# Eight-core perceiver kernel: order of the latent attention's first pairs, and the first four queries rotated from four banks

### What is the reference?

```python
q_hk = (hidden_q @ Wq.T).reshape(Bv, Sv, H, K)             # H=16, K=128
q_big = jnp.einsum('bshk,hkq->bshq', q_hk, w_kc_q)         # 384 wide
q_big = _apply_rope(q_big, sin_q[None, :, None, :], cos_q[None, :, None, :])
kv_r = _apply_rope(kv_c, sin_k[None], cos_k[None])         # kv_c 1601 x 128
q_r = jnp.einsum('bshq,hqr->bhsr', q_big, W_qr)
k_r = jnp.einsum('bld,hdr->bhlr', kv_r, W_kr)
scores = jnp.einsum('bhsr,bhlr->bhsl', q_r, k_r)
attn = jax.nn.softmax(scores, axis=-1)
ctx_c = jnp.einsum('bhsl,bld->bhsd', attn, kv_r)
ctx_lat = jnp.einsum('bhsd,hkd->bhsk', ctx_c, w_kc_kv)
return ctx_lat.transpose(0, 2, 1, 3).reshape(Bv, Sv, H * K) @ Wo.T
...
x = x + _L0_xattn_ref(_layernorm(x), ctx_512, ...)
x = x + _L0_attn_ref(_layernorm(x), ...)
x = x + _L0_ffn_ref(_layernorm(x), ...)      # weights rounded to float8_e4m3fn
x = x + _L1_xattn_ref(...); x = x + _L1_attn_ref(...); x = x + _L1_ffn_ref(...)
```

### What was edited?

It reorders the work of pairs 0 to 3 and of the second half of the queries on TensorE, VectorE and ScalarE. The first four expanded queries go to four PSUM banks and, rotated, to four buffers, all `q_big` ahead of the first `q_turn`. The first probabilities are turned into bank 6; the second half's ranks go to bank 7. The first query weights come in four loads rather than two, the first expansion weights in two with the sine and cosine tables between, the gate and up weights of the feed-forward in two parts each, and the gate part starts earlier, ahead of kckv; fdown now stands ahead of aw. The rounding steps are shared out differently: three lead (not one), none beside pair 1, one fewer before the last pair, five in the tail. The semaphores of the split loads, and the bank functions in the helpers, follow from that and are left out below.

```diff
+    qa_odd, qb_odd = at("qa_odd", [P, 2, DCQ], 183.5), at("qb_odd", [P, 2, DCQ], 186.5)
+    rotated = lambda n: (qa_odd[:, n % 2], qb_odd[:, n % 2]) if n in (2, 3) else (qa[:, n % 2], qb[:, n % 2])
...
-    qb_bank = lambda n: (2 if n < 4 else 4) + n % 2
-    qrT_bank = lambda n: 4 + n % 2 if n < 4 else 7
+    qb_bank = lambda n: n if n < 4 else 4 + n % 2
+    qrT_bank = lambda n: 4 + n % 2 if n < 4 else 6
+    rank_bank = lambda hf: 6 + hf
+    et_bank = lambda n: 6 if n < 2 else 4 + n % 2
...
-        if n < 4:
+        if n == 1:
+            pe.wait_ge(S["et_ready"], 1)
+        elif n in (2, 3):
-        else:
+        elif n >= 4:
-            ins = pe.transpose(ps[:, 4 + n % 2, i * P:(i + 1) * P], Ex[:, g % 2, j * P:(j + 1) * P], ident)
+            ins = pe.transpose(ps[:, et_bank(n), i * P:(i + 1) * P], Ex[:, g % 2, j * P:(j + 1) * P], ident)
...
+        if n == 0:
+            pe.wait_ge(S["qrT_ready"], NP0)
...
-    R_LEAD, R_PAIR, R_TAIL, R_NET = 1, (0, 2, 2, 2, 2, 2, 2), 4, 1
+    R_LEAD, R_PAIR, R_TAIL, R_NET = 3, (0, 0, 2, 2, 2, 2, 1), 5, 1
...
-            for i in range(2):
-                sp.dma_start(wq[:, 2 * hf:2 * hf + 2, 2 * i:2 * i + 2], a["wq"][hf, i]).then_inc(wq_loaded[2 * hf + i], 16)
-            sp.dma_start(kcq[:, hf], a["kcq"][hf]).then_inc(kcq_loaded[hf], 16)
+                for c in range(NC):
+                    sp.dma_start(wq[:, 0:2, c], a["wq"][0, c // 2][:, :, c % 2]).then_inc(wq_loaded[c], 16)
+                sp.dma_start(kcq[:, 0, 0:2], a["kcq"][0][:, 0:2]).then_inc(kcq_loaded[0], 16)
+                sp.dma_start(kcq[:, 0, 2:4], a["kcq"][0][:, 2:4]).then_inc(kcq_loaded[1], 16)
+            else:
+                for i in range(2):
+                    sp.dma_start(wq[:, 2:4, 2 * i:2 * i + 2], a["wq"][1, i]).then_inc(wq_loaded[NC + i], 16)
+                sp.dma_start(kcq[:, 1], a["kcq"][1]).then_inc(kcq_loaded[2], 16)
+        sp.wait_ge(S["q_full"], 1)
+        sp.dma_start(fw[:, 0, 0:8], a["fgate"][:, 0:8]).then_inc(fw_loaded[0], 16)
+        sp.wait_ge(S["q_full"], 2)
+        sp.dma_start(fw[:, 0, 8:NFQ], a["fgate"][:, 8:NFQ]).then_inc(fw_loaded[1], 16)
-        sp.wait_ge(S["q_full"], 2)
-        sp.dma_start(fw[:, 0], a["fgate"]).then_inc(fw_loaded[0], 16)
+        sp.wait_ge(S["qb_full"], 4)
+        sp.dma_start(fw[:, 1, 0:6], a["fup"][:, 0:6]).then_inc(fw_loaded[2], 16)
...
-        sp.dma_start(fw[:, 1], a["fup"]).then_inc(fw_loaded[1], 16)
+        sp.dma_start(fw[:, 1, 6:NFQ], a["fup"][:, 6:NFQ]).then_inc(fw_loaded[3], 16)
-        sp.wait_ge(S["qabs_ready"], 2)
+        sp.wait_ge(S["qabs_full"], 2)
+        sp.dma_start(fw[:, 2], a["fdown"]).then_inc(fw_loaded[4], 16)
-        sp.dma_start(fw[:, 2], a["fdown"]).then_inc(fw_loaded[2], 16)
...
-                if c % 2 == 0:
-                    pe.wait_ge(wq_loaded[2 * hf + c // 2], 16)
+                    pe.wait_ge(wq_loaded[c], 16)
+                elif c % 2 == 0:
+                    pe.wait_ge(wq_loaded[NC + c // 2], 16)
...
         def q_big(n):
             hf, j = divmod(n, 4)
+            if n in (0, 2, 4):
+                pe.wait_ge(kcq_loaded[n // 2], 16)
             if j == 0:
-                pe.wait_ge(kcq_loaded[hf], 16)
                 pe.wait_ge(S["qT_ready"], hf + 1)
-            if j >= 2:
-                if hf:
-
-                    pe.wait_ge(S["et_ready"], j - 1)
-                else:
-                    pe.wait_ge(S["qb_used"], n - 1)
+            if n >= 6:
+                pe.wait_ge(S["qb_used"], n - 1)
             for gg in range(2):
                 ins = mm(pe, ps[side[gg], qb_bank(n), 0:DCQ], qT[:, j, gg * T:(gg + 1) * T], kcq[:, hf, j, gg, :], True, True)
             ins.then_inc(S["qb_full"], 1)
...
-                    pe.wait_ge(S["qabs_ready"], 1)
+                    pe.wait_ge(S["et_ready"], 2)
-                ins = pe.transpose(ps[:, qrT_bank(n), cols], qa[:, n % 2, cols], ident)
+                ins = pe.transpose(ps[:, qrT_bank(n), cols], rotated(n)[0][:, cols], ident)
-                    ins = mm(pe, ps[:, qrT_bank(n), cols], qb[:, n % 2, cols], ident, False, True)
+                    ins = mm(pe, ps[:, qrT_bank(n), cols], rotated(n)[1][:, cols], ident, False, True)
...
         queries(0, range(NC))
         queries_turn(0)
-        q_big(0)
         for n in range(4):
-            if n + 1 < 4:
-                q_big(n + 1)
+            q_big(n)
+        for n in range(4):
             q_turn(n)
         keep_warm(pe, 6, 7)
         for n in range(4):
...
         half_scores(pe, 1, 0)
         queries_turn(1)
         half_scores(pe, 1, 1)
+        turn_probs(pe, 0, 0)
         q_big(4)
         q_big(5)
-        turn_probs(pe, 0, 0)
+        turn_probs(pe, 0, 1)
+        half_scores(pe, 2, 0)
         q_big(6)
         q_turn(4)
+        q_big(7)
+        q_turn(5)
+        half_scores(pe, 2, 1)
         q_rank(4)
-        turn_probs(pe, 0, 1)
-        q_turn(5)
-        half_scores(pe, 2, 0)
-        q_big(7)
-        q_rank(5)
         q_turn(6)
         turn_probs(pe, 0, 2)
+        q_rank(5)
+        q_turn(7)
         turn_probs(pe, 0, 3)
         q_rank(6)
-        q_turn(7)
-        half_scores(pe, 2, 1)
         q_rank(7)
+        mix(pe, 0, 0)
+        turn_probs(pe, 1, 0)
+        mix(pe, 0, 1)
+        turn_probs(pe, 1, 1)
+        half_scores(pe, 3, 0)
+        mix(pe, 0, 2)
+        mix(pe, 0, 3)
         q_abs(1)
-        for g in range(1, NP0 - 1):
-            if g >= 2:
+        turn_probs(pe, 1, 2)
+        turn_probs(pe, 1, 3)
+        half_scores(pe, 3, 1)
+        for g in range(2, NP0 - 1):
+            if g >= 3:
                 half_scores(pe, g + 1, 0)
-                project(pe, g - 2)
+            project(pe, g - 2)
+            if g >= 3:
                 half_scores(pe, g + 1, 1)
             for k in range(3):
                 mix(pe, g - 1, k)
                 if k == 2:
                     mix(pe, g - 1, 3)
                 turn_probs(pe, g, k)
-            if g >= 2:
-                project_out(pe, g - 2)
+            project_out(pe, g - 2)
             turn_probs(pe, g, 3)
         g = NP0 - 1
         project(pe, g - 2)
...
         exps(0)
         et_copy(act, 0, 0)
-        turned_copy(4)
         exps(1)
         et_copy(act, 0, 1)
+        turned_copy(4)
         turned_copy(5)
+        round_sizes(act, 1)
         turned_copy(6)
+        round_sizes(act, 1)
+        turned_copy(7)
         et_copy(act, 0, 2)
         et_copy(act, 0, 3)
-        round_sizes(act, R_LEAD)
-        turned_copy(7)
-        round_sizes(act, 1)
+        exps(2)
+        round_sizes(act, R_LEAD - 2)
+        et_copy(act, 1, 0)
         ranks_copy(1)
-        exps(2)
-        for g in range(1, NP0):
+        et_copy(act, 1, 1)
+        pv_copy(act, 0)
+        et_copy(act, 1, 2)
+        et_copy(act, 1, 3)
+        abs_copy(1)
+        lat_copy(act, 0)
+        round_sizes(act, R_PAIR[2])
+        for g in range(2, NP0):
             if g + 1 == NP0:
                 pv_copy(act, g - 1)
             for k in range(4):
                 et_copy(act, g, k)
                 if g + 1 < NP0:
-                    if k == 0 and g >= 2:
+                    if k == 0:
                         exps(g + 1)
-                    if k == 1 and g == 1:
-                        abs_copy(1)
-                        round_sizes(act, R_PAIR[1] - 1)
                     if k == 1:
                         pv_copy(act, g - 1)
                 elif k == 1:
...
-            if n >= 2:
-                dve.wait_ge(S["qrT_full"], n - 1)
+            if n >= 4:
+                dve.wait_ge(S["qrT_full"], n - 1 if n >= 6 else n - 3)
-            dve.tensor_tensor(qa[:, n % 2, :], q, cosq, ALU.mult)
-            dve.tensor_tensor(qb[:, n % 2, 0:half], q[:, half:DCQ], sinq[:, 0:half], ALU.mult)
-            ins = dve.tensor_tensor(qb[:, n % 2, half:DCQ], q[:, 0:half], sinq[:, half:DCQ], ALU.mult)
+            by_cos, by_sin = rotated(n)
+            dve.tensor_tensor(by_cos, q, cosq, ALU.mult)
+            dve.tensor_tensor(by_sin[:, 0:half], q[:, half:DCQ], sinq[:, 0:half], ALU.mult)
+            ins = dve.tensor_tensor(by_sin[:, half:DCQ], q[:, 0:half], sinq[:, half:DCQ], ALU.mult)
...
         dve.wait_ge(S["q_full"], 2)
         dve.wait_ge(S["qT_full"], 1)
         dve.tensor_scalar(q_sb, ps[:, 4, :], rs, None, ALU.mult).then_inc(S["q_copied"], 1)
+        part_maximum(1, 0)
         turned_queries(1)
+        part_maximum(1, 1)
+        rotate(4)
         normed(0)
-        rotate(4)
-        maxima(1)
         rotate(5)
+        part_maximum(2, 0)
         rotate(6)
+        rotate(7)
+        part_maximum(2, 1)
         normed(1)
-        rotate(7)
-        part_maximum(2, 0)
-        part_maximum(2, 1)
         round_whole(dve, R_LEAD)
-        abs_rest(1)
         normed(2)
-        round_whole(dve, R_PAIR[1])
         for g in range(2, NP0 - 1):
             maxima(g + 1)
+            if g == 2:
+                abs_rest(1)
```

(19 more changed lines are left out.)

### What did one profiled run look like?

How to read it: one execution, slowest core, us unless ns; L and a number is a source line. 1 busy time by engine, 2 the same in 40 slices (tenths; PEclk the granted TensorE clock), 3 DMA queues, 4 the chain that set the end, 5 groups by cost and what they waited for, 6 DMA issues and landing times.

```text
span 234.4 us, 3956 instructions; the slowest of 8 cores (229.7 to 234.4 us)
## 1 busy us (share of the span) xinstructions
PE 211.0 (90%) x1603; PEld 150.7 (64%) x1603; DVE 143.3 (61%) x324; ACT 95.2 (41%) x206; POOL 6.6 (3%) x13
## 2 busy tenths in 40 slices
PE   8667699797889799999999988999899999999994
PEld 8324686566888789988885565486653343877462
DVE  1315955656269999999998896776551135227400
ACT  3011153155683797697953353224312113012320
POOL 1000000131000000000000000000000010000000
PEclk9999999999799999999999999999999999999999
DMA  6999999999999999417053999999999999993000
GB/s 155 305 325 321 319 351 318 355 302 288 245 322 351 340 323 347 159 48 313 0 182 92 304 272 201 324 365 347 333 324 327 302 348 361 324 321 166 0 3 22
DMA packets 8462, 60.96 MB, mean 260 GB/s; under 512 B 1764, under 2 KB 2532, under 8 KB 5500
## 3 DMA queue, kind: packets, MB, share of 16 engines
q1 hardware_dynamic: 8364, 60.64, 79.8%
q10 hardware_dynamic: 80, 0.07, 0.1%
HBM read 60.57 MB, written 0.13 MB: 259 GB/s over the span
## 4 chain that ended last, share of the span: by engine, by line
PE 48%; DMA 34%; DVE 9%; SPq 4%; ACT 2%; issue 2%; DVEq 0%
PE ps L250 41%; DMA hBg<-in_hBg 13%; DMA wkr<-in_wkr 9%; DMA fw<-in_fgate 7%; DMA fsc<-in_fsc 5%; PE ps L373 4%; SPq L644 1%; DVE fw L485 1%; DVE fw_q L486 1%; DVE s_st L1340 1%; PE ps L790 1%; ACT Ex L1163 1%; PE ps L926 1%; SPq L595 1%; PE ps L302 0%
## 5 line engine op out<-in xcount | busy, mean ns | idle before, releaser
L250 PE MATMUL ps<-kv,ET 128*128 128x128 f32 x182 | 24.3, 282 | 0.0
L441 ACT COPY ET<-ps 128x512 f32<-128x512 f32 (+2 forms) x32 | 16.9, 537 | 15.9 <-PE ps L373 13.9
L250 PEld LDWEIGHTS ps<-kv,ET 128*128 128x128 f32 x182 | 23.2, 199 | 0.0
L485 DVE TENSOR_TENSOR fw<-fw,fr_m 128x1024 f32<-128x1024 f32 x17 | 20.8, 1225 | 0.6
L486 DVE TENSOR_TENSOR fw_q<-fw,fr_m 128x1024 bf16<-128x1024 f32 x17 | 20.8, 1225 | 0.6
L475 ACT ACTIVATE fr_m<-fw 128x1024 bf16<-128x1024 f32 x18 | 19.1, 1062 | 1.8 <-DMA fw<-in_fgate 1.8
L1163 ACT ACTIVATE Ex<-ps,s_st 128x804 f32<-128x804 f32 (+2 forms) x24 | 16.7, 707 | 6.7 <-DVE s_st L1343 6.6
L373 PE MATMUL ps<-head,Ex 128*128 128x128 f32 x104 | 16.9, 282 | 2.2 <-ACT ET L441 1.6
L1340 DVE TENSOR_REDUCE s_st<-ps 128x1 f32<-128x804 f32 (+2 forms) x24 | 15.7, 702 | 3.0 <-PE ps L250 2.9
L373 PEld LDWEIGHTS ps<-head,Ex 128*128 128x128 f32 x104 | 12.6, 144 | 5.2 <-issue 3.2
L250 PE MATMUL ps<-kvT_hi,qabs_hi 128*128 128x402 f32 (+1 forms) x32 | 12.4, 387 | 0.0
(11 more groups left out here) (249 smaller groups left out, 401.7 us busy)
## 6 DMA issues: line engine op xcount, KB each, us to landing
wq<-in_wq SPq DMA_DIRECT2D x4, 1024.0 KB, 16.5
wo<-in_wo SPq DMA_DIRECT2D x2, 2048.0 KB, 25.2
gwv<-in_gwv SPq DMA_DIRECT2D x2, 2048.0 KB, 20.2
gwk<-in_gwk SPq DMA_DIRECT2D x2, 2048.0 KB, 16.9
gwo<-in_gwo SPq DMA_DIRECT2D x2, 2048.0 KB, 26.9
kcq<-in_kcq SPq DMA_DIRECT2D x2, 1536.0 KB, 19.5
fw<-in_fgate SPq DMA_DIRECT2D x1, 3072.0 KB, 15.8
fw<-in_fup SPq DMA_DIRECT2D x1, 3072.0 KB, 22.6
```

The source lines that it names most:

```text
L250: return pe.matmul(o, lhsT, rhs, start=first, stop=last, skip_group_check=True)
L441: act.copy(ET[:, 4 * k:4 * k + w, :].rearrange("p j r -> p (j r)"), ps[:, 4 + n % 2, 0:w * P]).then_inc(S["et_ready"], 1)
L485: link(dve.tensor_tensor(pair_of(fw, d), pair_of(fw, d), mark, ALU.add))
```

### How long did it take before?

| | us |
|---|---|
| kernel before, median of 3 | 235.97 (235.13 to 236.22) |
| profiled execution, its own time | 236.22 |
| span in the profile, slowest core (7) | 234.4 |
| spans of all cores | 229.7 to 234.4 |
| TensorE busy | 211.0 (90%) |
| VectorE busy | 143.3 (61%) |
| ScalarE busy | 95.2 (41%) |

### Did it help?

Change in run time: -0.56%.

The changed kernel takes 234.07 us (median of 22 runs) where the kernel before takes 235.63 us (22 runs): ratio 0.9944, 95% interval 0.9918 to 0.997. By this ratio the changed kernel is faster by 0.6%, 1.3 us, where 231.0 us (2.1% less) was forecast. The profiled execution took 235.46 us; its slowest core is core 4 with a span of 233.5 us, the cores lie between 228.2 and 233.5 us.

What follows compares the result with a forecast made beforehand. The prediction took TensorE to set the pace between 40 and 80 us, held up by avoidable waits and a lowered clock. From 236.0 us it took 5.5 us won and added 0.5 us charged: 231.0 us, range 227.8 to 235.2.

Steps and rivals of the forecast that it cites:

- the waits of pairs 0 to 3: TensorE between 40 and 80 us: waits for work that others could do earlier, with project(0) finished sooner, 5.5 us won.
- ScalarE's rounding steps between the last query copies: Part of the gate weights comes early, so these steps no longer wait for them; no separate size given.
- pair 1's maximum: Taken ahead of the rotations, it should come near 44.6 us and not 47.2.
- the lower clock between 60 and 70 us: TensorE's granted clock averages 0.83 there, which costs about 1.7 us more.
- TensorE's wait of 1.5 us for a query copy: Between 40 and 80 us, the copy stood behind a rounding step whose weights landed late; counted as avoidable.
- the wait of 1.6 us at 77.6 us: TensorE's wait for probabilities of pair 3, to be gone with pair 3's scores put between the first mixes.
- the four banks and the finer query loads: At the start they win nothing by themselves, since the rank products wait for wkr until 28.8 us.
- a longer gap: TensorE's idle time before wkr grows from 1.8 to some 4 us and may lower the clock; 0.5 us charged.
- What is won before stays won: From 80 us to the latent attention's end TensorE hardly waits, and later weight loads move with its steps.
- strongest counter-case: wkr lands 1 us later, the longer gap halves the clock (3 us), only 3 us are won: 237 us.

### Where the prediction was right and where it failed

The forecast was 231.0 us with a range of 227.8 to 235.2 us against 235.97 us before; measured were 234.07 us, beside 235.63 us for the kernel before in the same comparison. The direction and the range held, the size did not: 0.6% and not 2.1%. Below, marks are means of the eight cores of one profiled execution of each kernel.

**The main cause of the small gain** is the new share of the rounding steps, of which the forecast said nothing at this place: one step fewer in the pair before the last, one more (five) in the tail. VectorE is idle for 2.58 us when it has the time, since ScalarE makes the next step's sizes only behind the last copy of turned probabilities of the pair before the last, and then comes to the layer norm about 2 us late. TensorE stands idle for 2.4 us, and in seven of eight cores its clock falls for the projections behind it, which take 7.1 us and not 5.4 us. Together the step from the end of the latent attention to the next block's channel scores grew from 7.1 to 10.6 us, a loss of 3.5 us against 6.3 us won before it. With the old share put back in the changed kernel it took 7.0 us again; with the new share alone put into the kernel before it took 10.5 us, and that kernel was slower by 0.86% (0.27% to 1.44%). With the gap filled by idle products the projections took 5.38 us in all eight cores, so it is the gap that lowers the clock.

**The size of the middle was near, two of its readings were not.** The forecast took the waits of pairs 0 to 3 for removable and won 5.5 us. The stretch from the first scores to the end of the latent attention shrank by 6.3 us, from 86.7 to 80.4 us; in the other kernels with the new order it took 81.0 to 82.4 us, in those with the old one 86.4 to 86.8 us. Waits that the trace lists for TensorE between 40 and 112 us fell from 5.9 to 1.1 us, which is 4.8 us of it; the other 1.5 us were not traced further. Two of its steps came as described: ScalarE's rounding steps between the last query copies no longer wait for the gate weights (four cores waited 0.7 to 2.0 us before, none after), and pair 1's maximum, which the forecast put 2.6 us earlier, came on the slowest cores 1.3 us behind the end of the pair's scores (48.4 to 49.7 us) and not 4.0 us (43.2 to 47.2 us). But the forecast read its terms from the slowest core, core 7. The 1.7 us that it counted for the lower clock between 60 and 70 us belonged to that core alone; the other seven show a clock of 1.00 there in the kernel before. TensorE's wait of 1.5 us for a query copy stood on cores 3 and 7 alone (1.8 and 1.5 us; at most 0.6 us on the others). That the sum still came near is in part luck. And the wait of 1.6 us at 77.6 us was put down to pair 3's probabilities: TensorE there turns pair 2's, and waits for a copy that ScalarE had behind pair 3's exponentials, which had waited 2.57 us for VectorE.

**The front was mis-sized.** The forecast said that the load wkr bounds the first rank products, that the four banks and the finer query loads win nothing there, and charged 0.5 us for a longer gap. The order of bytes is the same, but three more loads are issued ahead of wkr, and wkr is issued 2.8 us later (10.4 us and not 7.6 us), some 0.9 us for each. In the first 6 us the loads move 105 GB/s in the mean of the cores, not 134, from 12 to 18 us 298, not 314; by 18 us they have moved 0.34 MB less, which is 1.0 us at the 330 GB/s that follow. The ranks, wkr's first user, begin 1.7 us later, in four cores they run at the lower clock (4.3 to 4.5 us and not 2.9 us), and the first scores come 2.1 us later. The kernel before with only these finer loads had its first scores 1.7 us later; the changed kernel without them got 1.4 us back. Over all traces the ranks begin at 30.1 to 30.3 us in the four kernels with the finer loads and at 28.6 to 29.1 us in the four without, so the term that was put at nothing is about 1.4 us. Whether it is the loads' issue time or their smaller packets is not told apart. The charge of 0.5 us for the longer gap was near: with the old loads the new order has its first scores at 35.8 and 36.1 us, the old order at 35.4 and 35.9 us. The forecast had a later wkr (1 us) as a part of its strongest counter-case, and that was the likely case.

**"What is won before stays won" was the false step.** The forecast checked that TensorE does not wait between 80 us and the end of the latent attention, and took from this that the gain would be passed on whole. It did not follow VectorE, which in the kernel before was busy 9.7 to 9.8 us of every 10 between 70 and 110 us on core 7; there it ended its last rounding step at 124.5 us and a small step behind it at 124.9 us, just where the layer norm begins:

```profile
123.32 1.23 DVE L486 TENSOR_TENSOR fw_q<-fw,fr_m 128x1024 bf16<-128x1024 f32 x1
124.46 0.41 DVE L1418 TENSOR_SCALAR a_bias<-a_bias 64x512 f32<-64x512 f32 x1
124.93 0.43 DVE L266 BATCH_NORM_STATS2 ln_st<-x 128x6 f32<-128x256 f32 x1
```

That left no slack for a fifth step of 2.9 us in the tail. What the runs showed in place of a gain passed on whole is the 3.5 us lost at this step. And behind it stand loads: with the tail put right, VectorE waited 1.6 us in the mean for the scales of the feed-forward (0.1 us in the changed kernel), and with the front put right as well, six cores waited up to 3.0 us for the first output weights. That kernel, with the old share and the old first loads, took 232.97 us, ratio 0.9814 (0.9731 to 0.9897), which is near the size that was forecast for the change as it stood.

What stays open: how much each of the two losses costs in time. By the marks the share costs more (3.5 us against about 1.4 us for the finer loads), but timed against the kernel before the share alone costs 0.86% and the finer loads alone 1.7%, from few executions and with an interval from nothing to 3.4%, and the changed kernel was not timed beside them. Open are also the 1.5 us of the middle, and which part of the change won the middle: the new order, the four banks, the earlier gate weights and the earlier rounding steps stand together in every run.

### What carries over to other kernels?

When a change shortens one engine's stretch, follow every other engine to the end of that stretch, and look for the one whose work ends last there: its slack, and what work is moved out of its way, limit what is passed on. Work shared out "in the gaps" must be moved with the partner that feeds it, else the engine that got the time stands idle and the tail gets longer. Splitting the first loads to have a part sooner made what was issued behind them later here, by 2.8 us at the issue and 1.7 us at the first user for three added loads. And a wait or a clock that is read from the slowest core should be looked up on the other cores before it is counted.

### What did the runs show of the hardware?

- Behind an idle gap of 2.4 us on TensorE the projections ran in part at the lower clock in 7 of 8 cores (projections of 6.9 to 7.1 us against 5.38 us), again in 7 of 8 when the gap was made in the kernel before, and in 6 of 8 in the changed kernel with the old first loads. With the gap filled by idle products, or closed, it was 0 of 8.
- SyncE's loads take 0.4 to 1.2 us each to issue at the start of the kernel, and with three more issues ahead of it wkr enters the queue 2.8 us later and its first user starts 1.7 us later. The Trainium skill, "DMA: Bandwidth & Descriptors", Anatomy of one DMA, says, of loads issued by gpsimd, that the DMA engines do not wait on semaphores and just consume their queues, while any such wait happens on the issuing sequencer before dispatch. For SyncE's loads the trace fits this: on core 7 of the kernel before, SyncE itself waits 19.7 us for TensorE before it issues the gate weights.
- Idle products of 128x128 in float32 cost 0.23 us each at full clock (20 of them 4.63 us); each shows as two instructions in the timeline.
